# Clearing the queries' padding by DMA, placing the keys' parts through device memory, and issuing later queries' transfers after the first gathers

## What was changed

- GpSimd no longer clears `qa[96:128]`; two DMA transfers copy zeros from `kup`, which GpSimd has cleared before. GpSimd's memset of `vaug` goes to VectorE, between the choice of experts and the slots.
- The keys' parts go to device memory in one transfer, and from there to `ka` and `kup` in six, in place of twelve transfers into `ka` and three from `ka` to `kup`.
- Of the queries' transfers, those of pairs 0 and 1 stay ahead; those of pairs 2 to 7 are issued once TensorE has transposed the rows of two tiles.
- TensorE ranks the tokens before the first query block; ScalarE's fills of `ka` and `kup` are spread between its other work.
- VectorE's compare for `hot_row` is eight operations on a bfloat16 row of numbers in place of one on float32.

```diff
@@ -186,6 +186,7 @@
         same_head = sb("same_head", [P, P])
         tokid = sb("tokid", [P, NT])
         iota_p = sb("iota_p", [P, P])
+        iota_b = sb("iota_b", [P, P], BF16)
         place = sb("place", [P, 4, NT])
 
 
@@ -360,9 +361,11 @@
         v_ps, v_sb = sem("v_ps"), sem("v_sb")
         ones_ready = sem("ones_ready")
 
-        cleared, filled = sem("cleared"), sem("filled")
+        cleared, minus_ready, ka_ones, kup_ones = sem("cleared"), sem("minus_ready"), sem("ka_ones"), sem("kup_ones")
+        zeros_in = sem("zeros_in")
         low_ps, keys_in = sem("low_ps"), sem("keys_in")
-        K_IN, KUP_IN = 16 * 3 * KV, 16 * 3 * (KV + 1)
+        KEYS_IN = 16 * (1 + 3 + 3)
+        keys_dram = nc.dram_tensor("keys", [2, KV * HD, NTOK], F32, kind="Internal").ap()
 
         q_in = [sem(f"q_in{i}") for i in range(2)]
         Q_IN = (96, 3 * 96)
@@ -445,24 +448,29 @@
                     sp.dma_start(qa[32 * r:32 * r + 32, pair, :].bitcast(F32), q_parts[at:at + 32, pair // 4, w, :].bitcast(F32)
                                  ).then_inc(q_in[0 if pair < 2 else 1], 16)
 
+            sp.wait_ge(cleared, 1)
+            for half in range(2):
+                sp.dma_start(qa[96:P, KV * half:KV * (half + 1), :].bitcast(F32), kup[0:32].bitcast(F32)).then_inc(zeros_in, 16)
             load_expert(m0, 0, 0)
             store_xn(m0, 0)
             for e in range(1, m0.ring):
                 sp.wait_ge(m0.w_loaded, 32 * e)
                 load_expert(m0, e, e)
-            sp.wait_ge(filled, KV)
             sp.wait_ge(lo_ready, NB)
-            for kv in range(KV):
+            sp.dma_start(keys_dram.rearrange("w p n -> p w n"), k_parts[0:KV * HD].bitcast(F32)).then_inc(keys_in, 16)
+            sp.wait_ge(ka_ones, KV)
+            sp.wait_ge(zeros_in, 32)
+            sp.wait_ge(keys_in, 16)
+            for keys, at in ((ka, 0), (kup, HD)):
                 for r, w in ((0, 0), (1, 1), (2, 0)):
-                    sp.dma_start(ka[32 * r:32 * r + HD, kv, :].bitcast(F32), k_parts[HD * kv:HD * (kv + 1), w, :].bitcast(F32)
-                                 ).then_inc(keys_in, 16)
+                    sp.dma_start(keys[32 * r + at:32 * r + at + HD].bitcast(F32),
+                                 keys_dram[w].rearrange("(h d) n -> d h n", d=HD)).then_inc(keys_in, 16)
             sp.wait_ge(lo_ready, 2 * NB)
-            for pair in range(4):
-                place_queries(pair)
-            sp.wait_ge(cleared, 1)
-            sp.wait_ge(keys_in, K_IN)
-            for r in range(3):
-                sp.dma_start(kup[32 * r + HD:32 * r + 2 * HD].bitcast(F32), ka[32 * r:32 * r + HD].bitcast(F32)).then_inc(keys_in, 16)
+            place_queries(0)
+            place_queries(1)
+            sp.wait_ge(m0.x_ps, 2)
+            place_queries(2)
+            place_queries(3)
             sp.wait_ge(lo_ready, NB + 2 * CC)
             for pair in range(4, 8):
                 place_queries(pair)
@@ -528,10 +536,6 @@
                                pattern=[[1, P]], channel_multiplier=-1).then_inc(const, 1)
             pool.affine_select(out=heads, in_=heads, compare_op=ALU.is_ge, fill=0.0, base=HD - 1,
                                pattern=[[HD, P // HD], [0, HD]], channel_multiplier=-1).then_inc(const, 1)
-            pool.memset(vaug[:], 1.0).then_inc(cleared, 1)
-            pool.wait_ge(const, N_CONST)
-            pool.wait_ge(cleared, 2)
-            pool.memset(qa[96:P].bitcast(F32), 0.0).then_inc(cleared, 1)
 
             def move_rows(m, lag, ahead):
 
@@ -609,11 +613,11 @@
 
                 act.wait_ge(cleared, 1)
                 act.wait_ge(ones_ready, 1)
-                nc.scalar.activation(ka[:, kv, :], kup[:, kv, :].bitcast(F32), ACT.Identity, bias=one_at[:, 2, 0:1]).then_inc(filled, 1)
+                nc.scalar.activation(ka[:, kv, :], kup[:, kv, :].bitcast(F32), ACT.Identity, bias=one_at[:, 2, 0:1]).then_inc(ka_ones, 1)
 
             def fill_kup(kv):
                 nc.scalar.activation(kup[96:P, kv, :], kup[96:P, kv, :].bitcast(F32), ACT.Identity,
-                                     bias=one_at[96:P, 2, 1:2]).then_inc(filled, 1)
+                                     bias=one_at[96:P, 2, 1:2]).then_inc(kup_ones, 1)
 
             def high_part(n):
                 if n < NB:
@@ -634,24 +638,27 @@
                     nc.scalar.activation(q_parts[:, mm, 1, b * S:(b + 1) * S], ps[:, Q_BANKS[n - NB], :], ACT.Copy,
                                          scale=SCALE).then_inc(lo_ready, 1)
 
-            for kv in range(3):
-                fill_ka(kv)
             sqrt_var(0)
-            fill_ka(3)
+            fill_ka(0)
+            fill_ka(1)
             act.wait_ge(const, N_CONST)
             for w, factor in enumerate((1.0, 1.0 / SCALE)):
-                nc.scalar.activation(minus[:, w, :], ident[:], ACT.Copy, scale=-factor).then_inc(filled, 1)
+                nc.scalar.activation(minus[:, w, :], ident[:], ACT.Copy, scale=-factor).then_inc(minus_ready, 1)
             evacuate_xT(0)
+            fill_ka(2)
             turn_logits(m0, 0)
-            for kv in range(KV):
-                fill_kup(kv)
+            fill_ka(3)
+            fill_kup(0)
             high_part(0)
+            fill_kup(1)
             high_part(1)
             low_part(0)
+            fill_kup(2)
+            low_part(1)
             high_part(2)
-            low_part(1)
+            fill_kup(3)
+            low_part(2)
             high_part(3)
-            low_part(2)
             low_part(3)
             route_exp(m0)
             high_part(4)
@@ -887,8 +894,9 @@
                 nc.vector.tensor_scalar(m.hot_id[:, w, 0], m.hot_tile, tokid[:, 0:1], None, ALU.mult)
                 link(nc.vector.tensor_tensor(m.hot_id[:, w, 1], m.hot_tile,
                                              place[:, k, :].unsqueeze(2).to_broadcast([P, NT, T]), ALU.mult))
-                nc.vector.tensor_tensor(m.hot_row[:, w], row_of.unsqueeze(2).to_broadcast([P, NT, P]),
-                                        iota_p[:].unsqueeze(1).to_broadcast([P, NT, P]), ALU.is_equal).then_inc(m.hot_ready, 1)
+                for t in range(NT):
+                    last = nc.vector.tensor_scalar(m.hot_row[:, w, t, :], iota_b[:], row_of[:, t:t + 1], None, ALU.is_equal)
+                last.then_inc(m.hot_ready, 1)
 
             def integer_ids(m):
                 dve.wait_ge(m.hot_used, m.K)
@@ -937,8 +945,10 @@
                                     ).then_inc(ones_ready, 1)
             layernorm(0)
             dve.wait_ge(const, N_CONST)
+            nc.vector.tensor_copy(iota_b[:], iota_p[:])
             evacuate_xT(0)
             choose(m0)
+            nc.vector.memset(vaug[:], 1.0)
             first_slots(m0)
             pair_slots(m0)
             split_slots(m0)
@@ -948,11 +958,10 @@
             tile_experts(m0)
             weigh(m0)
             dve.wait_ge(v_ps, 1)
-            dve.wait_ge(cleared, 2)
             nc.vector.tensor_copy(vaug[:, :, :, 0:HD],
                                   ps[:, 3, :].rearrange("p (t h d) -> p t h d", t=NT, d=HD)).then_inc(v_sb, 1)
             dve.wait_ge(m0.xn_stored, 16)
-            dve.wait_ge(keys_in, K_IN)
+            dve.wait_ge(keys_in, 16)
             for kind, *which in steps0:
                 m = m0
                 if kind == "hidden":
@@ -1193,7 +1202,7 @@
 
             def low_part(n):
 
-                pe.wait_ge(filled, KV + 2)
+                pe.wait_ge(minus_ready, 2)
                 pe.wait_ge(hi_ready, n + 1)
                 if n < NB:
                     mm_(ps[0:KV * HD, 1 + n, :], minus[0:KV * HD, 0, 0:KV * HD], k_parts[0:KV * HD, 0, n * S:(n + 1) * S],
@@ -1204,9 +1213,9 @@
                         start=False, stop=True, skip_group_check=True).then_inc(low_ps, 1)
 
             low_part(0)
+            ranks(m0)
+            low_part(1)
             q_block(0)
-            low_part(1)
-            ranks(m0)
             q_block(1)
             low_part(2)
             for t in range(NT):
@@ -1300,9 +1309,8 @@
                     b, kv = divmod(g, KV)
                     free_unit(unit_of[kind, g, i])
                     if g == 0 and i == 0:
-                        pe.wait_ge(keys_in, KUP_IN)
-                        pe.wait_ge(filled, 2 * KV + 2)
-                        pe.wait_ge(cleared, 3)
+                        pe.wait_ge(keys_in, KEYS_IN)
+                        pe.wait_ge(kup_ones, KV)
                     if b == 0 and i == 0:
                         pe.wait_ge(q_in[min(kv, 1)], Q_IN[min(kv, 1)])
                     L = (qt + 1) * P
```

## The computation

```python
def layer0(x):                       # x: (2, 512, 256)
    xn = _layernorm(x, axis=-1)
    # attention: 16 heads of 16, 4 heads of keys and values, causal
    q = (xn @ Wq).reshape(B, S, 4, 4, 16)
    k = (xn @ Wk).reshape(B, S, 4, 16)
    v = (xn @ Wv).reshape(B, S, 4, 16)
    scores = einsum('bqkgd,bskd->bkgqs', q, k) * 16 ** -0.5   # masked, softmax
    att = einsum('bkgqs,bskd->bqkgd', softmax(scores), v).reshape(B, S, 256) @ Wo
    # experts: 16 of hidden width 448, each token takes 4
    topv, topi = top_k(xn @ gate_inp.T, 4)
    w = softmax(topv)
    y = sum over the 4 of w * (silu(xn @ W_gate.T) * (xn @ W_up.T)) @ W_down.T
    return x + att + y
# layer 1: the same form with linear attention (elu + 1) and
# 8 experts of width 128, 2 a token, and one shared expert
```

## The kernel as it stood

| | |
|---|---|
| time, median of 3 | 547.21 us |
| profiled execution | 549.06 us, its span 547.3 us |
| TensorE matmul busy | 474.2 us (87%) |
| VectorE / ScalarE / GpSimd busy | 295.4 / 185.1 / 154.3 us |
| 0 to 18 us of the span | TensorE 0.01 us busy, VectorE 16.35, GpSimd 15.19 |
| 49 to 63 us | TensorE 4.14 us busy, granted clock 0.50, DMA share 0.99 |
| 63 to 127 us | TensorE 62.25 us busy, granted clock 0.98, DMA share 0.45 |
| 127 to 400 us | TensorE 267.44 us busy, granted clock 0.99 |
| chain that ended last | TensorE 78%, VectorE 15%, issue 3%, DMA 2% |

### Profiler output for the unedited kernel

The page is one execution under the profiler, slowest core; times in us unless marked ns, Lnnn a source line. Parts: engine busy times, 40 slices in busy tenths (PEclk is TensorE's granted clock), DMA queues, the critical chain, the costliest instruction groups (busy, mean ns, idle before and its releaser), DMA issues.

```text
span 547.3 us, 7884 instructions
## 1 busy us (share of the span) xinstructions
PE 474.2 (87%) x2275; PEld 314.2 (57%) x2275; DVE 295.4 (54%) x892; ACT 185.1 (34%) x425; POOL 154.3 (28%) x165
## 2 busy tenths in 40 slices
PE   0693699999999999999999999999866999789960
PEld 0351366666666666666666666666445445768840
DVE  9688145444445455545545455433399555725535
ACT  4541122223334334334333343343530461114420
POOL 9102133232232223232323222121100002764550
PEclk9997699999999999999999999999857899899985
DMA  6469935244441444143143111100535400441226
GB/s 208 150 172 177 224 123 197 66 142 143 139 140 45 137 140 140 35 146 123 49 140 131 45 37 40 30 22 20 198 131 179 158 0 20 105 97 58 86 80 230
DMA packets 24630, 61.61 MB, mean 113 GB/s; under 512 B 5216, under 2 KB 11744, under 8 KB 24544
## 3 DMA queue, kind: packets, MB, share of 16 engines
q1 hardware_dynamic: 17392, 42.50, 25.2%
q0 software_dynamic: 6720, 18.36, 11.2%
q10 hardware_dynamic: 480, 0.26, 0.2%
HBM read 43.93 MB, written 12.45 MB: 103 GB/s over the span
## 4 chain that ended last, share of the span: by engine, by line
PE 78%; DVE 15%; issue 3%; DMA 2%; ACT 1%; POOL 0%; DVEq 0%; POOLq 0%; SPq 0%; ACTq 0%
PE ps L1272 26%; PE ps L1292 15%; DVE acc L931 4%; PE ps L1283 4%; PE ps L1345 4%; PE ps L1155 4%; PE ps L1312 4%; PE ps L1333 3%; PE ps L1398 3%; PE ps L1259 2%; PE ps L1169 2%; PE ps L1444 1%; PE ps L1102 1%; PE ps L1390 1%; DVE rstd L773 1%
## 5 line engine op out<-in xcount | busy, mean ns | idle before, releaser
L1272 PE MATMUL ps<-m0wug,xgT 128*128 x376 | 160.7, 550 | 0.7 <-ACT xgT L593 0.7
L980 DVE CUSTOM_DVE_ANT_0 xT<-ps,mask_qk 128x128 f32<-128x128 f32 (+3 forms) x128 | 62.3, 486 | 87.4 <-PE ps L1312 87.3
L563 POOL DMA_INDIRECT m0y<-vf,m0dest x47 | 49.4, 1051 | 183.3 <-DVE vf L973 183.3
L697 ACT ACTIVATE pT<-ps 128x512 f32<-128x512 f32 (+3 forms) x128 | 56.0, 442 | 122.2 <-PE ps L1333 122.1
L1292 PE MATMUL ps<-m0wd,hT 112*128 x376 | 90.1, 382 | 0.0
L1272 PEld LDWEIGHTS ps<-m0wug,xgT 128*128 128x128 f32 x376 | 66.4, 193 | 40.3 <-issue 39.6
L1292 PEld LDWEIGHTS ps<-m0wd,hT 112*128 112x128 f32 x376 | 68.9, 190 | 13.5 <-issue 5.1
L549 POOL DMA_INDIRECT xg<-m0x,m0ids x47 | 45.7, 972 | 92.9 <-PE ps L1259 59.0
L675 ACT COPY hT<-ps 112x512 f32<-112x512 f32 x47 | 27.5, 586 | 51.6 <-PE ps L1283 51.0
L549 POOL DMA_INDIRECT later<-m1x,m1ids x23 | 21.9, 951 | 80.6 <-DVE m1ids L899 73.9
L973 DVE COPY vf<-ps 128x256 f32<-128x256 f32 x47 | 20.0, 425 | 44.3 <-PE ps L1292 44.3
(11 more groups left out here) (246 smaller groups left out, 657.1 us busy)
## 6 DMA issues: line engine op xcount, KB each, us to landing
m0wug<-in_wug SPq DMA_DIRECT2D x16, 896.0 KB, 4.9
m0wd<-in_wd SPq DMA_DIRECT2D x16, 448.0 KB, 6.1
m0wug<-m0y SPq DMA_DIRECT2D x8, 512.0 KB, 3.8
qa<-q_parts SPq DMA_DIRECT2D x24, 128.0 KB, 2.3
m0wug<-in_wug SPq DMA_DIRECT2D x1, 2048.0 KB, 9.6
pT<-m1y SPq DMA_DIRECT2D x8, 256.0 KB, 4.5
acc<-in_x SPq DMA_DIRECT2D x2, 512.0 KB, 4.2
m0x<-xn SPq DMA_DIRECT2D x1, 1024.0 KB, 5.6
```

Of the source, the lines that this page charges most:

```text
L563: pool.indirect_dma_start(out=m.y_dram, out_offset=bass.IndirectOffsetOnAxis(ap=m.dest[:, n:n + 1], axis=0), in_=ysb[:, n % YBUF, :], in_o ...
L697: nc.scalar.activation(pT[:, kb % 2, j, kb * P:S], ps[:, 1 + n % 2, kb * P:S], ACT.Exp).then_inc(p_sb, 1)
L980: nc.vector.tensor_tensor_reduce(xT[:, 0, 0:L], ps[:, 0, 0:L], mask_qk[:, S - L:S], 1.0, NEG, ALU.add, ALU.max, rowmax[:, g, i:i + 1]).the ...
L1272: last = mm_(ps[:, bank, 0:m.H], xgT[:, t % 2, c, :], m.wug[:, bass.ds(slot, 1), c, part, :].rearrange("p a n -> p (a n)"), start=c == 0, ...
```

## A guess before measuring

The prediction took a serial chain through VectorE, TensorE and DMA to bound the kernel's front, so gains there move the end one for one. Its terms, 6.7 + 0.7 + 4.0 = 11.4 us less, gave 535.8 us, range 531.5 to 540.5.

## On the chip

New time over old: 0.9863, so faster.

The changed kernel took 539.72 us (median of 4 runs, 539.40 to 540.68), the kernel before 548.01 us beside it (median of 4, 545.53 to 549.23). The ratio is 0.9863, 95% interval 0.9838 to 0.9888: 7.5 us less by the ratio (548.01 x 0.0137), 8.3 by the medians.

What follows compares the result with a forecast made beforehand.

Steps and rivals of the forecast that it cites:

- first term: Front chain, VectorE's variance add held up while GpSimd clears the queries' padding: clearing by DMA gains about 6.7 us.
- second term: From choice of experts to first gather's issue: TensorE's query blocks and values projection set the time; 0.7 us gain, about 0 to 3.
- third term: First gather's issue to TensorE's first transpose, 9.1 us: with most transfers moved away, gather lands in about 4 to 5 us; about 4 us gain.
- way to the other side: Key path's seven transfers in series, 6.7 us each: keys complete at 73 us, 10 us more, 557 us; slower by over 1% 0.02.

## Review

### Why the prediction was right in direction and too large

The forecast was 535.8 us, 11.4 us less than the 547.21 it started from; measured were 539.72 us, 8.3 us less than the 548.01 of the kernel before beside it. It was the sum of three terms.

**The main cause: GpSimd's clearing had held up VectorE, and the first term was right.** Normalizing, which all of the routing waits for, could not start before a tiny VectorE operation. The prediction read this eight-column add of 6.84 us, which ended with GpSimd's clearing of 6.92 us, as held up by it, and took 6.7 us off for doing the clearing by DMA. Normalizing now starts at 10.75 us in place of 17.44, 6.69 us sooner, and the add takes 0.17 us. With the clearing put back on GpSimd and all else as changed, the add took 5.94 us, until the clearing ended, and the kernel took 545.92 us, 6.2 more than 539.72. By the Trainium skill, "SBUF — State Buffer", "Who interferes with whom", a VectorE scalar operation in a two-port mode and a GpSimd operation exclude each other from a shared pair of ports, and whichever comes second waits for the whole of the first. That this add runs in such a mode no trace shows; the times agree: the add started 0.11 us after the clearing (1.01 us when the clearing came sooner) and ended within 0.05 us of it.

**What the first term left out: whose gain it was.** It gave the whole 6.7 us to the clearing. With the clearing replaced alone in the kernel before, normalizing started at 13.13 us and the kernel took 544.40 us against 547.99: ScalarE was filling keys and loading a table until 11.84 us and made the square root wait. With ScalarE's new order added it started at 10.75 us. The sum was right because the change had both.

**The second term failed in its mechanism, and was small.** The prediction said that TensorE's query blocks and values projection would set the time of the first gather's issue, and that 0.7 us would be gained. The gain was 0.19 us, and VectorE set the time, as it had in the kernel before, where TensorE's first placing of ids waited 1.13 us for VectorE's compare. Ranks now start 0.05 us after the choice is written, in place of 1.43 us, but VectorE's memset of `vaug` then runs until 25.40 us, where the ranks are ready at about 24.9, and each of four placings became 0.17 us longer: 1.39 us for eight compares, 1.22 for the one before. So VectorE had its counts 1.0 us after the choice in place of 2.0; the four placings took back 0.7 us of this, and 0.2 us were lost ahead of the choice. With the single compare put back in the changed kernel, the gather was issued 30.84 us after the start of normalizing in place of 31.43. The Trainium skill, "VectorE: DVE Perf Modes", "The TRN2 errata — SBUF-src ops pay a fixed extra latency per instruction", says that each VectorE operation on SBUF pays a fixed cost whatever its size; the trace agrees in kind, eight operations of 128 columns on 16-bit numbers took longer than one of 1024 on 32-bit ones.

**The third term had the wait before the first transpose wrong, and this is most of the miss.** The prediction took the 9.1 us from the first gather's issue to TensorE's first transpose as the time in which the gather lands behind keys and queries, said that it would land in 4 to 5 us with most of them moved away, and took 4 us of gain. The gain was 1.97 us (9.13 to 7.16), and it was none of the landing: the rows landed 6.20 us after the issue before, and 7.12 us now. Three things were wrong.

- The reading: 2.93 of the 9.13 us came after the rows were there. In the changed kernel TensorE starts 0.04 us after them, and this is where the gain came from. What held TensorE for 2.93 us stays open. Between the table and its first transpose TensorE reads two entries of the table. It started 1.66 us after the table was written in the variant whose keys' and queries' moves come later, with nothing but gathers in the DMA engines, 4.95 us after it in the kernel before, and 5.11 us after it in the kernel that has only the clearing by DMA and ScalarE's new order (there 0.68 us after the rows). The last two copy keys from `ka` to `kup` at that time, and the changed kernel does not; that these copies slow the reading of the table is a guess that no run tested.
- The floor: with the keys' and queries' moves taken away from the gather, its rows landed 2.8 us after issue (median) and TensorE still started only 1.66 us after the table. In the kernel before that floor lay at 53.24 + 1.66 = 54.90 us, so no more than 3.3 us of the 58.19 could be gained.
- The load: "most of them moved away" was not so. Six key reads and six query transfers, 2.25 MB, were still ahead, at 126 GB/s and a DMA share above 1 from 34 to 40 us (the queries' transfers of the kernel before had moved 208 GB/s from 43 to 49 us). The last of them landed 18.0 us after the first key read was issued, and the gathered rows 0.21 us later. The first transpose came 18.3 us after the first key read in the changed kernel, and 18.9, 18.9 and 19.3 us in three variants of it (the clearing back on GpSimd; the later queries' transfers not held back; the single compare), though their gathers were issued 30.84 to 32.5 us after the start of normalizing. With the single compare alone put back the gather was issued 0.58 us sooner (41.60 against 42.18), the key read 2.8 us later, and the first transpose came 3.8 us later. When all of these moves were issued after the first transpose, the first score waited until 19.3 us after the first key read, and the kernel took 555.84 us. The gather's landing follows the end of these moves, not its own issue.

The sum of the terms as the traces have them is 6.69 + 0.19 + 1.97 = 8.85 us, with 0.45 us that go with an earlier return of TensorE's clock and 0.3 us behind. The traces are 9.6 us apart where the medians are 8.3, since the profiled execution of before was 1.05 us above its median and that of after 0.32 us below.

The way to the other side, that seven transfers of the key path in series, 6.7 us each, would make the first score wait until 73 us, did not come: the first score ran at 54.13 us. The six reads were in the DMA engines together and landed some 2 us one after another, so the keys were complete 19.9 us after the store of their parts was issued (26.14 to 46.00), where that case had 47 us. The queries behind them were complete at 49.09 us, 5.0 us before the first score.

### What to carry to other kernels

A tiny operation of several microseconds that ends together with another engine's long one is worth more than the busy table says: move the long one off, and look at once for who is next in line, here ScalarE's fills ahead of a square root. Divide a wait for a transfer into its landing and what comes behind it, before you take a gain for either. A transfer on a critical path does not get faster by being issued sooner while an older, slow set of transfers fills the DMA engines; count the bytes in flight and the rate at which that set moves, and find the floor that other waits set.

### What the runs showed of the hardware that I had not expected

- Reads from device memory that write 16 partitions moved at about half the rate of transfers that write 32, with the DMA engines counted as full both times. In the changed kernel the reads of the keys (16 partitions each) fill the window from 34 to 40 us; from 46 to 48 us the queries move (32 partitions each, 0.41 MB) and the first of the gathered rows (0.12 MB):

```profile
34.00:40.00 6.00, 4.78 (x41) 2.21 (x39) 5.86 (x26) 3.51 (x6) 0.00 (x0) 1.00 1.05 126
46.00:48.00 2.00, 0.00 (x0) 0.00 (x0) 1.49 (x6) 0.00 (x0) 0.95 (x1) 0.50 1.04 264
```

  So larger transfers from device memory did not make the keys' moves short; they made them occupy the DMA engines, with six reads in 14.9 us (31.07 to 46.00) where the copies into `ka` alone had taken 10.4 us (33.13 to 43.52) at a share of 0.58 (34 to 40 us). No run changed the number of partitions by itself, and the queries' transfers come from SBUF and not from device memory. The old path's rates do not bear on this: SyncE issued one of its transfers every 0.63 us or more, of 64 KB each for keys and 128 KB for queries, which alone allows no more than 104 and 207 GB/s.
- A small operation that looks held up beside GpSimd still stands at the start of the changed kernel. VectorE's first operation, on 4 columns, takes 4.65 us while GpSimd clears `kup` (3.51 us from 1.01 us on) and goes on with its other constants, where an operation on 8 columns took 0.17 us with GpSimd quiet. That this is the same hold is read from the times alone:

```profile
1.09 4.65 DVE L943 TENSOR_SCALAR one_at<-one_at 128x4 f32<-128x4 f32 x1 [1.09 <-POOL one_at L502]
```

  The first half of the input landed at 4.23 us, so at most some 1.5 us could lie here, an estimate from these times. No run moved it.
- VectorE's other operations beside GpSimd's memsets were not held up: the eight variance aggregations from 8.59 us took 0.64 us while GpSimd cleared `vaug` (8.09 to 9.04), and as much after the change.
- The same early stage differs between executions. The router's eight products took 3.61 us in the changed kernel's profile and 4.46 us in that of the variant which issues the keys' and queries' moves after the first transpose, whose code is the same up to there, from nearly the same start (14.82 and 14.89 us), at a granted clock of 1.00 in the rows of both. The cause is open, and it is a reason not to read one trace for less than 1 us.
